# Building the slot list of a mixture-of-experts router: column tables as products of two small tables, eight tiles to an operation

### What does this kernel compute?

```python
logits = jnp.clip(xf @ router_w.T, -CLAMP, CLAMP)
top_v, top_i = jax.lax.top_k(logits, K)                       # K = 2
ev = jnp.exp(top_v - jnp.max(top_v, axis=-1, keepdims=True))
top_p = ev / (jnp.sum(ev, axis=-1, keepdims=True) + 1e-12)
experts, tokens = top_i.reshape(-1), jnp.repeat(jnp.arange(T), K)
oh = (experts[:, None] == jnp.arange(E)[None, :]).astype(jnp.int32)
pos = jnp.take_along_axis(jnp.cumsum(oh, axis=0) - 1, experts[:, None], axis=1)[:, 0]
C = max(1, math.ceil(T * K * CAP_FACTOR / E))                 # 1280
kept = pos < C
slot = jnp.where(kept, experts * C + pos, E * C)
buf = jnp.zeros((E * C + 1, D), x.dtype).at[slot].set(xf[tokens])
# per expert: buf -> silu(g) * u -> h -> y; out[token] += weight * kept * y[slot]
```

### Which lines change?

The column table of a pair is now a product: an expert table with the token's number (`ohv`, made once by GpSimd for all pairs) times a table of the ten tiles (`ohj`, made by VectorE for eight tiles at a time). One operation multiplies eight tables: VectorE those of the first choice, GpSimd those of the second. The rows that VectorE makes are made three or four to an operation, and ScalarE makes 36 of the 64 instead of 46, one to an operation as before. Columns (80) are now the stationary side of the 64 matmuls and the rows, widened to 130 steps, the moving side. The differences are formed by VectorE (`hits`), and the last small matmul turns the result round. The arithmetic that made a slot number out of expert and place falls away, since the expert is in the column table.

```diff
@@ -46,14 +47,23 @@
 
 C_ID, C_TRI, C_MASK = 0, P, 2 * P
 C_IOTA = C_MASK + SW
-C_REV = C_IOTA + P
+C_REV = C_IOTA + STEPS
 C_TOK = C_REV + E
-C_DIF = C_TOK + NT
-C_DUMP = C_DIF + P
+C_DUMP = C_TOK + 2 * NT
 C_SEG = C_DUMP + SC
 C_META = C_SEG + E * NT
 C_EPS = C_META + 6
 C_N = C_EPS + 2
+
+
+CT = 8
+CHUNKS = NT // CT
+ACT_SHARE = (5, 4)
+
+
+def by_act(c, T):
+
+    return T % CT < ACT_SHARE[c]
...
-    c[:, C_IOTA:C_IOTA + P] = r[None, :]
+    c[:, C_IOTA:C_IOTA + STEPS] = np.arange(STEPS)[None, :] - 1
     c[:, C_REV:C_REV + E] = E - np.arange(E)[None, :]
-    c[:, C_TOK:C_TOK + NT] = r[:, None] * NT + np.arange(NT)[None, :] + 1
-    c[:, C_DIF:C_DIF + P] = 0.5 * np.eye(P) - 0.5 * np.eye(P, k=1)
-    c[P - 1, C_DIF] = 0.5
+    token = r[:, None] * NT + np.arange(NT)[None, :] + 1
+    for choice in range(2):
+        share = [0.5 if by_act(choice, T) else 1.0 for T in range(NT)]
+        c[:, C_TOK + choice * NT:C_TOK + (choice + 1) * NT] = token * np.array(share)[None, :]
...
-PAIRS = [(n, n // 2, n % 2) for n in range(2 * NT)]
-POOL_COLS = [n for n in range(2 * NT) if n % 3 == 2]
-DVE_COLS = [n for n in range(2 * NT) if n % 3 != 2]
-DVE_ROWS = [n for n in range(2 * NT) if n % 7 in (3, 6)]
-ACT_ROWS = [n for n in range(2 * NT) if n % 7 not in (3, 6)]
+ACT_ROWS = [(q, c, T) for q in range(CHUNKS) for c in range(2) for T in range(q * CT, q * CT + CT) if by_act(c, T)]
...
-        self.row = sb("row", [P, 2 * NT, P], F32R)
-        self.col = sb("col", [P, 2 * NT, SC], F32R)
-        self.steps = sb("steps", [P, SC])
+        self.row = sb("row", [P, 2, NT, STEPS], F32R)
+        self.col = sb("col", [P, 2, NT, E, TILES_E], F32R)
+        self.steps = sb("steps", [P, P])
+        self.hits = sb("hits", [P, P])
...
-        act.wait_ge(self.s_pc, 2)
-        for n, T, c in PAIRS:
-            if n in DVE_ROWS:
-                continue
-            nc.scalar.activation(self.row[:, n, :], self.iota, ACT.Sign, bias=self.brow[:, c, T:T + 1]).then_inc(self.s_row, 1)
-
-    def token(self, n, T):
-
-        return self.tok2[:, T:T + 1] if n in DVE_ROWS else self.cst[:, C_TOK + T:C_TOK + T + 1]
-
-    def columns(self, pool):
+        act.wait_ge(self.s_pc, 1)
+        for q, c, T in ACT_ROWS:
+            nc.scalar.activation(self.row[:, c, T, :], self.iota, ACT.Sign, bias=self.brow[:, c, T:T + 1]).then_inc(self.s_row, 1)
+
+    def weighted(self, pool):
         nc = self.nc
-        pool.wait_ge(self.s_set, 3)
-        pool.wait_ge(self.s_pc, 2)
-        for n, T, c in PAIRS:
-            if n in POOL_COLS:
-                nc.gpsimd.tensor_scalar(self.col[:, n, :], self.iota[:, 0:SC], self.pcf[:, 1, c, T:T + 1], self.token(n, T),
-                                        ALU.is_equal, ALU.mult).then_inc(self.s_colp, 1)
+        pool.wait_ge(self.s_sel, 1)
+        tokens = self.cst[:, C_TOK:C_TOK + 2 * NT].unsqueeze(2).to_broadcast([P, 2 * NT, E])
+        nc.gpsimd.tensor_tensor(self.ohv[:, :, :, :].rearrange("p c t e -> p (c t) e"), self.oh[:, :, :, :].rearrange("p c t e -> p (c t) e"),
+                                tokens, ALU.mult).then_inc(self.s_ohv, 1)
+
+    def columns(self, eng, engine, c, q):
+
+        t = slice(q * CT, (q + 1) * CT)
+        shape = [P, CT, E, TILES_E]
+        engine.wait_ge(self.s_ohv, 1)
+        engine.wait_ge(self.s_oj, q + 1)
+        return eng.tensor_tensor(self.col[:, c, t, :, :], self.ohv[:, c, t, :].unsqueeze(3).to_broadcast(shape),
+                                 self.ohj[:, c, t, :].unsqueeze(2).to_broadcast(shape), ALU.mult)
+
+    def pool_columns(self, pool):
+        for q in range(CHUNKS):
+            self.columns(self.nc.gpsimd, pool, 1, q).then_inc(self.s_colp, 1)
...
-        for c in range(2):
-            ins = V.tensor_tensor(self.ohr[:, c, :, :], oh[:, c, :, :], self.rank[:, :, :].rearrange("p e t -> p t e"), ALU.mult)
-        chain(ins)
+        chain(V.tensor_tensor(self.ohr[:, :, :, :], oh[:, :, :, :],
+                              self.rank[:, :, :].rearrange("p e t -> p t e").unsqueeze(1).to_broadcast([P, 2, NT, E]), ALU.mult))
         chain(V.tensor_reduce(self.rk[:, :, :], self.ohr[:, :, :, :], AX_X, ALU.add))
-        V.tensor_scalar(self.kept[:, :, :], self.rk[:, :, :], float(CAP), None, ALU.is_lt)
-        chain(V.scalar_tensor_tensor(out=self.slot[:, :, :], in0=META[:, :, 0:2].rearrange("p t c -> p c t"), scalar=-float(CAP),
-                                     in1=self.rk[:, :, :], op0=ALU.mult, op1=ALU.add))
-        chain(V.scalar_tensor_tensor(out=self.slot[:, :, :], in0=self.kept[:, :, :], scalar=-16384.0, in1=self.slot[:, :, :],
-                                     op0=ALU.mult, op1=ALU.add))
-        chain(V.tensor_scalar(self.inv[:, :, :], self.slot[:, :, :], float(SLOTS + 16384), None, ALU.add))
+        chain(V.tensor_copy(self.inv[:, :, :], self.rk[:, :, :]))
         V.tensor_scalar(self.pci[:, 1, :, :], self.inv[:, :, :], 7, None, ALU.logical_shift_right)
         chain(V.tensor_scalar(self.pci[:, 0, :, :], self.inv[:, :, :], P - 1, None, ALU.bitwise_and))
         V.tensor_scalar(self.brow[:, :, :], self.pci[:, 0, :, :], -1.0, 0.5, ALU.mult, ALU.add).then_inc(self.s_pc, 1)
         V.tensor_copy(self.pcf[:, :, :, :], self.pci[:, :, :, :]).then_inc(self.s_pc, 1)
         dve.wait_ge(self.s_pc, 2)
-        dve.wait_ge(self.s_set, 3)
-
-        for n, T, c in PAIRS:
-            if n in DVE_COLS:
-                V.tensor_scalar(self.col[:, n, :], self.iota[:, 0:SC], self.pcf[:, 1, c, T:T + 1], self.token(n, T), ALU.is_equal,
-                                ALU.mult).then_inc(self.s_col, 1)
-            if n in DVE_ROWS:
-                V.tensor_scalar(self.row[:, n, :], self.iota, self.pcf[:, 0, c, T:T + 1], 0.5, ALU.is_ge,
-                                ALU.subtract).then_inc(self.s_rowd, 1)
+
+        def tiles_of(q):
+
+            shape = [P, 2, CT, TILES_E]
+            V.tensor_tensor(self.ohj[:, :, q * CT:(q + 1) * CT, :], self.iota[:, 1:1 + TILES_E].unsqueeze(1).unsqueeze(1).to_broadcast(shape),
+                            self.pcf[:, 1, :, q * CT:(q + 1) * CT].unsqueeze(3).to_broadcast(shape), ALU.is_equal).then_inc(self.s_oj, 1)
+
+        tiles_of(0)
+        for q in range(CHUNKS):
+            if q + 1 < CHUNKS:
+                tiles_of(q + 1)
+            self.columns(V, dve, 0, q).then_inc(self.s_col, 1)
+            for c in range(2):
+                t = slice(q * CT + ACT_SHARE[c], (q + 1) * CT)
+                shape = [P, CT - ACT_SHARE[c], STEPS]
+                V.tensor_tensor(self.row[:, c, t, :], self.iota.unsqueeze(1).to_broadcast(shape),
+                                self.pcf[:, 0, c, t].unsqueeze(2).to_broadcast(shape), ALU.is_ge).then_inc(self.s_rowd, 1)
         V.tensor_tensor(META[:, :, 3], META[:, :, 2], self.ex[:, :], ALU.mult).then_inc(self.s_meta, 1)
 
         dve.wait_ge(self.s_f, 1)
-        V.tensor_copy(self.steps[:, :], self.bank[2][:, 0:SC]).then_inc(self.s_fs, 1)
-        v_ps = self.bank[2][:, P:P + SC]
+        chain(V.tensor_copy(self.steps[0:SC, :], self.bank[2][0:SC, 0:P]))
+        V.tensor_tensor(self.hits[0:SC, :], self.bank[2][0:SC, 1:1 + P], self.steps[0:SC, :], ALU.subtract).then_inc(self.s_fs, 1)
+        v_ps = self.bank[3][:, 0:SC]
...
-        for n, T, c in PAIRS:
-            if n in POOL_COLS:
-                pe.wait_ge(self.s_colp, POOL_COLS.index(n) + 1)
-            else:
-                pe.wait_ge(self.s_col, DVE_COLS.index(n) + 1)
-            if n in DVE_ROWS:
-                pe.wait_ge(self.s_rowd, DVE_ROWS.index(n) + 1)
-            else:
-                pe.wait_ge(self.s_row, ACT_ROWS.index(n) + 1)
-            ins = nc.tensor.matmul(bank[2][:, 0:SC], self.row[:, n, :], self.col[:, n, :], start=(n == 0), stop=(n == 2 * NT - 1))
+        for q in range(CHUNKS):
+            for c in range(2):
+                if c == 0:
+                    pe.wait_ge(self.s_col, q + 1)
+                else:
+                    pe.wait_ge(self.s_colp, q + 1)
+                for T in range(q * CT, (q + 1) * CT):
+                    if by_act(c, T):
+                        pe.wait_ge(self.s_row, ACT_ROWS.index((q, c, T)) + 1)
+                    else:
+                        pe.wait_ge(self.s_rowd, 2 * q + c + 1)
+                    ins = nc.tensor.matmul(bank[2][0:SC, 0:STEPS], self.col[:, c, T, :, :].rearrange("p e j -> p (e j)"), self.row[:, c, T, :],
+                                           start=(c == 0 and T == 0), stop=(c == 1 and T == NT - 1))
         ins.then_inc(self.s_f, 1)
         pe.wait_ge(self.s_fs, 1)
-        nc.tensor.matmul(bank[2][:, P:P + SC], self.cst[:, C_DIF:C_DIF + P], self.steps[:, :], start=True, stop=True).then_inc(self.s_f, 1)
+        nc.tensor.matmul(bank[3][:, 0:SC], self.hits[0:SC, :], self.cst[0:SC, C_ID:C_ID + SC], start=True, stop=True).then_inc(self.s_f, 1)
...
             nc.clear_and_free_semaphores(used)
-            R.columns(pool)
+            R.weighted(pool)
+            R.pool_columns(pool)
```

(10 more changed lines are left out.)

### What did one profiled run look like?

One profiled execution on the slowest core, in us unless ns is written; L12 is line 12 of the kernel. 1 busy time (PEld: TensorE's weight loads), 2 busy tenths in 40 slices (PEclk: granted clock), 3 DMA queues, 4 the chain that ended last, 5 costly groups with the idle time before them and its releaser, 6 DMA issues. The chain is left out here.

```text
span 1550.5 us, 36273 instructions
## 1 busy us (share of the span) xinstructions
PE 1468.0 (95%) x11755; PEld 1428.1 (92%) x11755; DVE 1015.2 (65%) x2854; ACT 732.5 (47%) x1755; POOL 775.5 (50%) x793
## 2 busy tenths in 40 slices
PE   8999985999999999999948999999999999999993
PEld 7888864999999999999948999999999999999993
DVE  6999976667667667667575656565565655566455
ACT  5767654555555445545443334343433434344333
POOL 4677655566566566655553344434444334433433
PEclk9999995999999999999958999999999999999996
DMA  8122133244244244342613132313132131421117
GB/s 261 42 69 66 42 83 87 69 101 103 42 96 101 48 95 98 49 126 34 204 37 110 27 110 34 116 28 109 28 105 45 27 109 28 115 34 28 28 24 227
DMA packets 64548, 123.47 MB, mean 80 GB/s; under 512 B 14304, under 2 KB 52832, under 8 KB 61792
## 3 DMA queue, kind: packets, MB, share of 16 engines
q0 software_dynamic: 36416, 46.58, 18.3%
q1 hardware_dynamic: 28064, 76.07, 13.6%
HBM read 79.71 MB, written 42.90 MB: 79 GB/s over the span
## 5 line engine op out<-in xcount | busy, mean ns | idle before, releaser
L966 POOL DMA_INDIRECT acc<-ysb,IDX x160 | 259.1, 1619 | 130.9 <-ACT ysb L1068 64.9
L1105 DVE TENSOR_TENSOR E_hraw<-E_sg,bank 128x256 f32<-128x256 f32 x320 | 134.4, 420 | 285.1 <-ACT E_sg L1036 215.1
L959 POOL DMA_INDIRECT E_mg<-meta,IDX x160 | 151.0, 943 | 336.5 <-DVE E_gate L1089 308.9
L1160 PE MATMUL bank<-E_xT,ws 128*128 128x256 f32 x960 | 271.9, 283 | 5.0 <-DVE E_xT L1080 5.0
L1161 PE MATMUL bank<-E_xT,ws 128*128 128x256 f32 x960 | 271.3, 283 | 0.0
L1162 PE MATMUL bank<-E_xT,ws 128*128 128x256 f32 x960 | 271.2, 283 | 0.0
L1116 DVE TENSOR_TENSOR E_hT<-E_hraw,E_hT 128x256 fp32r<-128x256 f32 x640 | 259.1, 415 | 0.0
L1112 DVE CAST E_hT<-E_hraw 128x256 fp32r<-128x256 f32 x640 | 206.7, 323 | 59.3 <-ACT E_hraw L1039 35.0
L1036 ACT ACTIVATE E_sg<-bank 128x256 f32<-128x256 f32 x320 | 121.5, 384 | 255.5 <-PE bank L1162 246.1
L1160 PEld LDWEIGHTS bank<-E_xT,ws 128*128 128x128 f32 x960 | 182.6, 190 | 6.0 <-issue 5.8
L1160 PE MATMUL bank<-ws,E_hT 128*128 128x256 f32 x640 | 183.9, 287 | 0.0
(11 more groups left out here) (211 smaller groups left out, 4000.0 us busy)
## 6 DMA issues: line engine op xcount, KB each, us to landing
wraw<-in_w_ffn SPq DMA_DIRECT2D x8, 3072.0 KB, 10.6
wraw<-in_w_moe SPq DMA_DIRECT2D x8, 2048.0 KB, 13.2
X<-acc SPq DMA_DIRECT2D x16, 512.0 KB, 5.5
acc<-x SPq DMA_DIRECT2D x32, 128.0 KB, 1.7
xn<-xn SPq DMA_DIRECT2D x32, 128.0 KB, 1.7
acc<-X POOLq DMA_DIRECT2D x4, 1024.0 KB, 8.2
acc<-X SPq DMA_DIRECT2D x8, 512.0 KB, 2.7
out<-C_xo SPq DMA_DIRECT2D x8, 512.0 KB, 5.4
```

The source lines that it names most:

```text
L959: nc.gpsimd.indirect_dma_start(out=mg[:, j, :], out_offset=None, in_=meta_dram, in_offset=at_slots(u, j)).then_inc(s_gm, 16)
L966: nc.gpsimd.indirect_dma_start(out=acc_dram, out_offset=at_slots(u, j), in_=ysb[:, j, :], in_offset=None, compute_op=ALU.add).then_inc(s_y ...
L1105: V.tensor_tensor(hraw[:, f % RING, :], sg[:, f % RING, :], bank[f % RING][:, UW:2 * UW], ALU.mult).then_inc(s_hm, 1)
L1160: nc.tensor.matmul(out, wh, mh, start=first, stop=False)
```

### How long did it take before?

| | us |
|---|---|
| median of 3 runs | 1555.77 |
| lowest, highest | 1552.95, 1558.17 |
| the profiled execution: time | 1552.29 |
| the profiled execution: span | 1550.5 |

### What was expected?

Both routings were taken to go into the end one for one, with ScalarE last in building the list: 4.2 us less, plus 0.7, minus 0.3, is 4.6 each, 9.2 for both; 1547 us forecast, between 1541 and 1555.

### Faster or slower?

About level: a run takes 0.29% less time than it did.

| | median us | ratio to before, 95% interval |
|---|---|---|
| before | 1553.36 (1549.21 to 1558.17, 15 runs) | 1 |
| after | 1549.45 (1546.81 to 1552.45, 15 runs) | 0.9971 (0.9962 to 0.9979) |

The account below looks back on a forecast made before the run.

Parts of the forecast that it names:

- That TensorE paced the list before, by its weight load: List building: TensorE's pace is its weight load's, falling from 0.234 to about 0.155 us a product, 9.9 us in all.
- That ScalarE's 36 rows, 10.6 us, would be the last: List building: ScalarE ends last, 10.6 us and four more products, 11.3 us, so 4.2 us less in each routing.
- VectorE's term, 2.4 us for eight tiles: List building: VectorE's product of 0.86 us with its rows and tile tables, 2.4 us for eight tiles, 9.6 us.
- the way to no gain: List building: load and moving columns still take 0.23 us, or VectorE and GpSimd slow each other; about 1557 us; same 0.21.
- The late start, 0.9 us: List building in each routing: TensorE starts its products 0.9 us later than before.
- The small terms: Each routing, outside list building: dropped slot arithmetic gives 0.7 us, the second operation on the steps takes 0.3 back.

### Why was the prediction right in direction and range, and twice too large?

**The main cause of what was measured.** Before, GpSimd's column tables set the pace of the list: one for every third product, 0.70 us each, which makes 0.233 us a product where TensorE itself needed 0.214. The change took both off the path and put VectorE there, held up by GpSimd. The two engines' operations that both read two tables from SBUF exclude each other, each waiting for the whole of the other. So the list got shorter by 1.2 us in the first routing (15.55 to 14.35 us) and not by the 4 us that each engine's work taken alone allows. With VectorE's step numbers read from PSUM instead of SBUF (ScalarE copies them there before the list), the pair of row operations fell from 2.25 to 1.16 us beside the running GpSimd product, the list to 11.39 us and the kernel to 1543.36 us, a ratio of 0.9933 (0.9912 to 0.9955) against 0.9971 (0.9962 to 0.9979) for the change as it is.

**Outcome.** 1547 us was forecast, from 1555.77 a gain of 8.8; measured was a ratio of 0.9971, about 4.5 us. A faster kernel had a chance of 0.73 and one that is the same 0.21, with no size from which a gain counts. The measured 1549.45 us lies in the forecast range; but that range, 1541 to 1555, also holds the 1553.36 us of the kernel before, so it would have held without any gain.

**That TensorE paced the list before, by its weight load.** Wrong, though the new pace came out near the forecast. Lines of the timeline before, from three windows (GpSimd makes the column table of every third product; one product is 0.414 us long):

```profile
243.54 1.48 PE L811 MATMUL bank<-R_col,R_row 128*128 128x80 f32 x6
...
251.26 0.69 POOL L708 TENSOR_SCALAR R_col<-cst,R_pcf,R_tok 128x80 fp32r<-128x80 f32 x1
251.33 0.44 PE L811 MATMUL bank<-R_col,R_row 128*128 128x80 f32 x1
...
251.94 0.70 POOL L708 TENSOR_SCALAR R_col<-cst,R_pcf 128x80 fp32r<-128x80 f32 x1
252.01 0.43 PE L811 MATMUL bank<-R_col,R_row 128*128 128x80 f32 x1
```

Early in the list the products pass at (1.48 - 0.414)/5 = 0.213 us. Later every third one starts 0.05 us after GpSimd has ended its table (251.26 + 0.69 = 251.95, the product at 252.01), from the fourth table to the last but one in both routings. So the mean of 0.234 us was GpSimd's 0.70 for three, and not the weight load's. For 80 instead of 128 stationary columns 0.155 us was forecast; measured were 0.133 where nothing waits. What was taken off for the 48 columns, 0.080, came out; the 0.02 us too much are the waits in the 0.234 that it was taken off from. That TensorE's own pace goes with its stationary columns is right: with the tables padded back to 128 columns, and 130 columns moving as in the change, the pace was 0.214 us and the kernel slower than before (ratio 1.0012, 1.0002 to 1.0022). The Trainium skill (TensorE: Matmul & The Clock Gate, LDWEIGHTS) says that a weight load's cost goes with its columns; by that rule 80 columns take 80/128 of 0.214, an estimate of 0.134 us, and the trace agrees with 0.133.

**That ScalarE's 36 rows, 10.6 us, would be the last.** Wrong for the change: they took 10.69 us, but TensorE waited for VectorE's rows three times and ended 3.7 us behind ScalarE. It is right of the kernel with the step numbers in PSUM, where the last weight loads wait for ScalarE's rows.

**VectorE's term, 2.4 us for eight tiles.** This is the step that cost half of the gain. Alone, VectorE needs 0.24 us for the tile table, 0.73 for the product and 1.09 for the rows, spaced as they follow one another: 2.06 us, less than forecast. It took 3.15 us, since the 1.1 us or so that GpSimd's product runs after VectorE's own has ended are waited out. Two runs show this to be a wait and no slowness of the operations: with all columns on VectorE, one product more for it, eight tiles took 2.79 us and the row pair 1.17; with three more GpSimd products that nothing reads, the pair took 3.35 us and the kernel was about 6 us slower than the change. Contention of the two engines was named in the forecast as the way to no gain, but without a price in the sum: it took both terms, 1.8 us for GpSimd's product (1.28 measured alone) and 2.4 for VectorE, as running side by side. The Trainium skill (SBUF - State Buffer, SBUF: two separate sides) says that the two share a port pair as an exclusive lock, taken by a VectorE operation with two SBUF inputs against a GpSimd operation that reads SBUF; the trace agrees: the row pair takes 2.25 us beside GpSimd's product with both inputs in SBUF, and 1.16 with one of them in PSUM.

**The late start, 0.9 us.** Too small in the first routing: TensorE's first product came 2.6 us after ScalarE's first row, where it had been 0.55, since GpSimd's product went first and VectorE's took 1.64 us instead of 0.81. In the second routing VectorE's went first, and the product came after 1.5 us, 0.9 later than before, as forecast.

**The small terms.** Right. From the first search for the best expert (230.56 before, 232.02 after) to ScalarE's first row the time fell from 11.43 to 10.56 us, 0.87 where 0.7 was forecast; from the last product to the finished list it rose from 1.59 to 1.97, 0.4 where 0.3 was forecast.

**What of the rest of the time.** In the first routing the pieces give 0.87 + 1.20 - 0.38 = 1.7 us; in the second, from the same search to the start of the operation that writes the list, 28.34 us before and 26.33 after, 2.0. Of this 0.3 us belong to the clock in this one trace: behind the list, from 805.0 to 806.7 us, it was granted at 1.00 (2.4 GHz), where it had been 0.50 (1.2 GHz) before, and the last two small matmuls took 0.45 instead of 0.71 us; TensorE had just passed the last 27 products without a wait. Together 3.7 us, within the measured gain (3.3 to 5.9 us by the interval). Nothing outside the routings is needed to explain it.

### What carries over to other kernels?

When work is dealt out to VectorE and GpSimd, add up the operations of both that read two SBUF tables as if one engine did them, and only then look for the longest engine: here VectorE's 2.06 and GpSimd's 1.28 us, 3.3 for eight tiles, where 3.15 was measured. If that sum is the longest, take one input out of SBUF (a constant table fits a PSUM bank) or leave the work to VectorE, which needed 0.73 us for a product that took GpSimd 1.28. Put the fewer columns on the stationary side when many small products follow one another: with 80 instead of 128 one took 0.133 instead of 0.214 us, at the granted clock of 0.50. And do not take an even pace for the engine's own before you have looked at what each operation starts behind: the even 0.234 us of TensorE were GpSimd's.

### What did the runs show of the hardware that was not expected?

The exclusion is by whole operations and goes by who comes first. VectorE's 160-element table, 0.31 us by itself, took 1.40 behind a GpSimd product in the run with three more of them; GpSimd's product, 1.28 us alone, took 1.74 when VectorE's had begun before it. Which of the two goes first is not fixed by the program: with the same instructions GpSimd had the first turn in the first routing (VectorE's product 1.64 us) and VectorE in the second (0.82 us). An input from PSUM lifts the exclusion without making VectorE's operation slower: 1.16 us a pair either way.
